# Graphs 0 to 9 apart instead of 0 to 11, and the first four expert tiles inside the last graph's turn

**Trace summary.** One profiled execution on the slowest core, in us unless ns is written; L12 is line 12 of the kernel. 1 busy time (PEld: TensorE's weight loads), 2 busy tenths in 40 slices (PEclk: granted clock), 3 DMA queues, 4 the chain that ended last, 5 costly groups with the idle time before them and its releaser, 6 DMA issues.

```text
span 503.4 us, 12202 instructions
## 1 busy us (share of the span) xinstructions
PE 435.5 (87%) x3197; PEld 367.0 (73%) x3197; DVE 396.0 (79%) x1800; ACT 332.1 (66%) x977; POOL 308.1 (61%) x336
## 2 busy tenths in 40 slices
PE   3879999999998999999976989999999999999600
PEld 2347778777676776777666879999999999989500
DVE  4334788898888989888887768689989989884764
ACT  2478888888887788878754556766657666656300
POOL 2121227676776767875755667677777777706772
PEclk9989999999999999999988899999999999999955
DMA  7633565975556755224113345666777677656422
GB/s 235 211 110 108 195 190 193 310 228 161 144 177 222 227 170 167 75 102 127 38 40 94 82 123 147 158 151 175 182 193 199 182 188 202 173 148 180 114 80 67
DMA packets 85399, 78.89 MB, mean 157 GB/s; under 512 B 10915, under 2 KB 70739, under 8 KB 84054
## 3 DMA queue, kind: packets, MB, share of 16 engines
q1 hardware_dynamic: 76566, 61.01, 42.6%
q0 software_dynamic: 8192, 16.86, 11.9%
q10 hardware_dynamic: 576, 0.26, 0.3%
HBM read 44.44 MB, written 33.65 MB: 155 GB/s over the span
## 4 chain that ended last, share of the span: by engine, by line
PE 41%; DVE 29%; ACT 13%; issue 9%; POOL 4%; DMA 2%; DVEq 1%; ACTq 0%; POOLq 0%; SPq 0%
PE bank L921 9%; PE bank L913 8%; POOL yy L572 4%; PE bank L817 4%; PE bank L795 4%; PE bank L777 3%; DVE no_edge L952 3%; DVE row_out L1016 3%; ACT relu L609 3%; PE bank L787 3%; PE bank L834 3%; DVE y L1242 2%; PE bank L907 2%; DVE w_cur L1218 2%; ACT prob L613 2%
## 5 line engine op out<-in xcount | busy, mean ns | idle before, releaser
L520 POOL DMA_INDIRECT expert_bins<-row_out,slots x128 | 136.4, 1066 | 46.8 <-issue 42.5
L572 POOL DMA_INDIRECT yy<-expert_results,slots x128 | 125.1, 978 | 55.8 <-issue 37.8
L723 ACT ACTIVATE hidT<-bank,b_cols 128x128 f32<-128x128 f32 x316 | 99.9, 371 | 41.8 <-PE bank L913 38.7
L921 PE MATMUL bank<-w_sb,hidT 128*128 x632 | 106.4, 292 | 0.1
L913 PE MATMUL bank<-xgT,w_cur 128*128 128x128 f32 x632 | 97.7, 277 | 5.3 <-ACT xgT L716 3.4
L913 PEld LDWEIGHTS bank<-xgT,w_cur 128*128 128x128 f32 x632 | 83.8, 193 | 7.2 <-ACT xgT L716 7.2
L921 PEld LDWEIGHTS bank<-w_sb,hidT 128*128 128x128 f32 x632 | 84.0, 193 | 2.9 <-issue 0.4
L795 PEld LDWEIGHTS bank<-vh,probT 128*128 128x128 f32 x512 | 64.2, 194 | 14.5 <-issue 13.9
L1242 DVE SCALAR_TENSOR_TENSOR y<-bank,xg 128x128 f32<-128x128 f32 x158 | 54.2, 344 | 24.9 <-PE bank L921 23.4
L974 DVE CUSTOM_DVE_ANT_0 prob<-bank,relu 128x512 f32<-128x512 f32 x64 | 43.4, 680 | 30.5 <-ACT relu L609 30.5
L787 PE MATMUL bank<-featT,qT 128*128 128x512 f32 x128 | 67.1, 606 | 0.0
(11 more groups left out here) (143 smaller groups left out, 752.4 us busy)
## 6 DMA issues: line engine op xcount, KB each, us to landing
adj_sb<-in_adj_dram SPq DMA_DIRECT2D x16, 1024.0 KB, 6.4
expert_bins<-xg SPq DMA_DIRECT2D x10, 1032.0 KB, 8.7
xg<-expert_bins SPq DMA_DIRECT2D x158, 64.5 KB
expert_results<-y SPq DMA_DIRECT2D x158, 64.0 KB
x_sb<-in_x_dram SPq DMA_DIRECT2D x16, 256.0 KB
out_dram<-x_sb SPq DMA_DIRECT2D x15, 256.0 KB
expert_bins<-row_out,slots POOLq DMA_INDIRECT x128
w_all<-in_L_ffn_w_dram SPq DMA_DIRECT2D x1, 2048.0 KB, 13.5
```

What stands on the lines that cost most here:

```text
L520: nc.gpsimd.indirect_dma_start(bins[u], bass.IndirectOffsetOnAxis(ap=slots[:, g, i, j:j + 1], axis=0), row_out[:, r, j, i, :], None).then_ ...
L572: nc.gpsimd.indirect_dma_start(yy[:, b, i, j * D:(j + 1) * D], None, results[0:rows, :], bass.IndirectOffsetOnAxis(ap=slots[:, g, i, j:j + 1],
L723: r = nc.scalar.activation(hidT[:, t % NB, c * P:(c + 1) * P], hidden_of(t, c), ACT.Relu, bias=b1_cols[:, bass.ds(e * FC + c, 1)])
L921: m2 = mm(out_psum(t), hidT[:, t % NB, c * P:(c + 1) * P], w2_sb[:, bass.ds((e * FC + c) * D, D)], start=False, stop=(c == FC - 1))
```

**Starting point.**

| what | value |
|---|---|
| time, median of 3 runs | 504.7 us (504.17 to 505.45) |
| time of the profiled execution | 505.3 us |
| its span | 503.4 us |
| TensorE matmul busy | 435.5 us (87%) |
| VectorE busy | 396.0 us (79%) |
| ScalarE busy | 332.1 us (66%) |
| GpSimd busy | 308.1 us (61%) |
| chain that ended last | TensorE 41%, VectorE 29%, ScalarE 13%, issue 9%, GpSimd 4% |

**Computes.**

```python
# graph attention on layernorm(x)
h = feat @ W
e = leaky_relu((h @ a_1).T + h @ a_2 + (h @ a_12) @ h.T, 0.2)
attention = softmax(where(adj > 0, e, -9e15))
x = x + elu(feat @ W_1 + (attention @ feat) @ W_2)
# routed experts on r = layernorm(x)
topk_vals, topk_idx = top_k(r @ gate_w + gate_b, 2)
expert_out = relu(r @ w1[e] + b1[e]) @ w2[e] + b2[e]      # e: the two chosen experts
z = r + sum(softmax(topk_vals) * expert_out)
x = x + layernorm(z) * gamma + beta
```

**Patch.** The first set of bins now holds graphs 0 to 9. It has 95 tiles and the second 63, where it was 111 and 47; the sum stays 158. The table that names the expert of each tile of the first set is made in turn 13, where it was turn 15. The groups of 8 tiles are counted anew so that a graph's last tile ends a group. The turn after the last graph's (turn 16, which held what is left of graphs 13, 14 and 15) is no longer a turn: TensorE, ScalarE and VectorE have a written list for it, in which the transposes and products of tiles 0 to 3 stand between the pieces of the graphs. The tiles' loop then starts at 4 (VectorE at 3). The transpose of the experts' first bias moves into turn 15, as do the first four weight copies.

```diff
-    GROUPS = ((0, 12), (12, G))
+    GROUPS = ((0, 10), (10, G))
...
-        STATS = {g: 41 + 8 * g if g < GROUPS[0][1] else 51 + 8 * g for g in range(G - 2)}
+        STATS = {g: 50 + 17 * g // 2 for g in range(G - 2)}
...
+        def group_of(t):
+
+            u = 0 if t < REAL[0] else 1
+            return (t - REAL[0] * u + 1) // PER + u * (REAL[0] // PER + 1)
+
+        def last_tile(g):
+
+            u = 0 if g < GROUPS[0][1] else 1
+            return min(8 * (g - GROUPS[u][0] + 1) + E - 1, REAL[u]) - 1 + REAL[0] * u
+
         def last_group(g):
 
-            u = 0 if g < GROUPS[0][1] else 1
-            tiles = min(8 * (g - GROUPS[u][0] + 1) + E - 1, REAL[u]) + (REAL[0] if u else 0)
-            return (tiles - 1) // PER
+            return group_of(last_tile(g))
...
# ScalarE
-            turns(body, 1)
+            turns(body, 0)
...
+            g = G - 1
+            pt_copy(g, 0)
+            x_copy(0)
+            pt_copy(g, 1)
+            x_copy(1)
+            rows_copy(g - 2)
+            act.wait_ge(s_tab_done, 1)
+            act.wait_ge(s_b1_cols, 1)
+            hidden_relu(0)
+            elu_exp(g - 1)
+            hidden_relu(1)
+            pt_copy(g, 2)
+            x_copy(2)
+            gate_weights(g - 2)
+            rows_out(g - 2)
+            hidden_relu(2)
+            pt_copy(g, 3)
+            x_copy(3)
+            hidden_relu(3)
+            elu_exp(g)
...
# TensorE
-            turns(body, 1)
+            turns(body, 0)
...
+            g, b = G - 1, (G - 1) % 2
+            prob_transposes(g, 0)
+            x_transpose(0)
+            prob_transposes(g, 1)
+            x_transpose(1)
+            rows_transposes(g - 2)
+            first(0)
+            logits(g - 2)
+            first(1)
+            prob_transposes(g, 2)
+            prob_transposes(g, 3)
+            x_transpose(2)
+            values(g, b, 0)
+            second(0)
+            first(2)
+            ranks(g - 2)
+            values(g, b, 1)
+            x_transpose(3)
+            second(1)
+            values(g, b, 2)
+            first(3)
+            values(g, b, 3)
+            second(2)
+
+            for step in range(4, NT + 2 * LAG):
...
-                if step in (5, 12):
-                    rows_transposes(G - 2 if step == 5 else G - 1)
                 if step in (7, 14):
-                    logits(G - 2 if step == 7 else G - 1)
+                    rows_transposes(g - 1 if step == 7 else g)
                 if step in (9, 16):
-                    ranks(G - 2 if step == 9 else G - 1)
+                    logits(g - 1 if step == 9 else g)
+                if step in (11, 19):
+                    ranks(g - 1 if step == 11 else g)
...
# VectorE
-            turns(body, 1)
+            turns(body, 0)
...
-            elu_parts(G - 1, (G - 1) % 2)
-            elu_sum(G - 1)
-            rows(G - 2)
-            stats(G - 1, TPG, s_bn2, s_mv2)
-            for t in range(NT):
+            g = G - 1
+            elu_parts(g - 1, 1 - g % 2)
+            for t in range(4, CA):
+                weights_copy(t)
+            gate(g - 2)
+            elu_sum(g - 1)
+            stats(g - 1, TPG, s_bn2, s_mv2)
+            inverse_sums(g)
+            out_of(0)
+            slot(g - 2)
+            weights_copy(CA)
+            out_of(1)
+            elu_parts(g, g % 2)
+            weights_copy(CA + 1)
+            out_of(2)
+            elu_sum(g)
+            rows(g - 1)
+            stats(g, TPG, s_bn2, s_mv2)
+            weights_copy(CA + 2)
+            for t in range(3, NT):
```

More of the change, by code:

```diff
@@ L342, in stored @@
         def stored(eng, q):
-            eng.wait_ge(s_st[q % SG], 16 * (q // SG * PER + min(PER, NT - q * PER)))
+            eng.wait_ge(s_st[q % SG], 16 * sum(group_of(t) <= q and group_of(t) % SG == q % SG for t in range(NT)))
         RING = [4, 5, 0, 1, 2, 3, 6, 7]
@@ L417, in _ @@
                 load_adj(g)
-                if g in (1, 3, 5, 7, 9, 11):
+                if g in (1, 3, 5, 7, 9):
                     blank(0, (g + 1) // 2)
-                if g in (8, 10, 12):
-                    blank(1, g // 2 - 4)
+                if g in (10, 11, 13, 15):
+                    blank(1, (g - 9) // 2 if g > 10 else 0)
                 if g + 2 < G:
@@ L460, in store_results @@
                 sp.wait_ge(s_y, t + 1)
-                sp.dma_start(results[pos(t) * P:(pos(t) + 1) * P, :], y[:, t % XS, :]).then_inc(s_st[t // PER % SG], 16)
+                sp.dma_start(results[pos(t) * P:(pos(t) + 1) * P, :], y[:, t % XS, :]).then_inc(s_st[group_of(t) % SG], 16)
             for n in range(NT + SD):
@@ L567, in gather_results @@
                 wait_for(pool, s_sum, g - YB + 1)
-                rows = (pos(min((q + 1) * PER, NT) - 1) + 1) * P
+                rows = (pos(max(t for t in range(NT) if group_of(t) == q)) + 1) * P
                 for i in range(TPG):
@@ L706, in body @@
                     features(k + 2)
-            turns(body, 1)
-            act.wait_ge(s_b1_cols, 1)
+            turns(body, 0)
             experts = TileNumbers(act, expert_i, E - 1)
-            experts.fetch(0)
             def x_copy(t):
@@ L729, in final_root_of @@
                 nc.scalar.activation(final_root[:, g % VB, :], final_var[:, g % VB, :], ACT.Sqrt).then_inc(s_root, 1)
-            for step in range(NT + LAG):
-                if step >= LAG:
+            g = G - 1
[18 more added lines that the diff above has]
+            elu_exp(g)
+            for step in range(4, NT + LAG):
+                if step >= LAG + 4:
                     hidden_relu(step - LAG)
@@ L736, in _ @@
                     x_copy(step)
[L737 to L743, removed]
+                if step in (8, 15):
+                    rows_copy(g - 1 if step == 8 else g)
+                if step in (10, 18):
+                    gate_weights(g - 1 if step == 10 else g)
+                    rows_out(g - 1 if step == 10 else g)
                 if step == 20:
@@ L850, in body @@
             def body(k, b, h):
[L851 to L854, removed]
                 if has(k, 1):
@@ L884, in body @@
                     queries(k + 1, 1 - b)
+                if k == G - 1:
+                    pe.wait_ge(s_late, 16 * LATE)
+                    pe.wait_ge(s_hv_sb, 2 * G)
+                    nc.tensor.transpose(bank[5][:, 0:E * FC], b1_rows[:, :], ident[0:E * FC, 0:E * FC]).then_inc(s_b1, 1)
                 if has(k, 1):
@@ L887, in body @@
                     values(k - 1, 1 - b, 3)
-            turns(body, 1)
+            turns(body, 0)
             pe.wait_ge(s_tab_done, 1)
-            pe.wait_ge(s_b1_cols, 1)
             pe.wait_ge(s_b2_sum, 16 * PARTS)
@@ L896, in _ @@
             experts.fetch(0)
-            graph_reads = {4: ((s_hv_sb, 2 * G),), 0: ((s_em, G * TPG),), 2: ((s_pte, 2 * G),), 3: ((s_pto, 2 * G),),
+            graph_reads = {4: ((s_hv_sb, 2 * G),), 5: ((s_b1_cols, 1),), 0: ((s_em, G * TPG),), 2: ((s_pte, 2 * G),), 3: ((s_pto, 2 * G),),
                            6: ((s_z, G),), 7: ((s_slot, G),)}
@@ L923, in second @@
                 m2.then_inc(s_mm2, 1)
-            for step in range(NT + 2 * LAG):
-                if 0 <= step - 2 * LAG:
+            g, b = G - 1, (G - 1) % 2
[22 more added lines that the diff above has]
+            for step in range(4, NT + 2 * LAG):
+                if step == 5:
+                    second(3)
+                if 4 <= step - 2 * LAG:
                     second(step - 2 * LAG)
                     experts.ahead(pos(step - 2 * LAG))
-                if 0 <= step - LAG < NT:
+                if 4 <= step - LAG < NT:
                     first(step - LAG)
@@ L1076, in body @@
                     elu_parts(k - 2, b)
-                if k == G:
-                    for t in range(4):
-                        weights_copy(t)
                 if has(k, 0):
@@ L1094, in body @@
                     inverse_sums(k - 1)
[L1095 to L1099, removed]
                 if has(k, 0):
@@ L1110, in body @@
                     rows(k - 2)
-                if k == G - 1:
+                if k == G - 2:
                     dve.wait_ge(s_late, 16 * LATE)
@@ L1114, in body @@
                     experts.fetch(0)
+                if k == G - 1:
+                    for t in range(4):
+                        weights_copy(t)
+                    dve.wait_ge(s_b1, 1)
+                    V.tensor_copy(b1_cols[:, :], bank[5][:, 0:E * FC]).then_inc(s_b1_cols, 1)
             def gate(g):
@@ L1239, in out_of @@
                 dve.wait_ge(s_mm2, t + 1)
-                if t % PER == 0 and t >= XS:
-                    stored(dve, (t - XS) // PER)
+                if t >= XS and (t == XS or group_of(t - XS) != group_of(t - XS - 1)):
+                    stored(dve, group_of(t - XS))
                 V.scalar_tensor_tensor(out=y[:, v, :], in0=out_psum(t), scalar=xg[:, v, D:D + 1], in1=xg[:, v, 0:D],
@@ L1307, in _ @@
                 out_of(t)
```

(10 more changed lines are left out.)

**Effect.** Run time stayed within half a per cent, up by 0.4%.

The kernel with the change took 508.16 us (median of 42 runs, 503.55 to 512.4), the kernel before 505.55 us (42 runs): a ratio of 1.004, 95% interval 1.0021 to 1.0059. It is a little slower. The ratio counts only executions up to 1.5% above their kernel's fastest, so it is smaller than that of the two medians.

What follows compares the result with a forecast made beforehand. TensorE was taken to bound the expert part, nothing to be full in the passage, and GpSimd's gathers to hold the end: 504.7 - 4.8 - 1.5 - 1.0 = 497.4 us, 8 times in 10 between 493.5 and 501.5.

Steps and rivals of the forecast that it cites:

- TensorE bounds the expert part: Expert part: TensorE busy 48.56 of 50 us, with 417 matmuls, about ten to a tile, so 1.20 us a tile.
- four tiles fit into 6.5 us of unused room: Passage from graphs to tiles, 260 to 275 us: four tiles of 1.20 us fill unused TensorE time, gaining 4.8 us.
- a clock that falls less gives 1.5 us more: Passage from graphs to tiles: TensorE waits less for graph 13's chain, so its granted clock falls less, gaining 1.5 us.
- the gathers of six graphs run as one chain: GpSimd at the end: chain begins 21.6 us earlier, lasts 20.6 us longer, gaining 1.0 us; the tiles' shift carries through whole.
- The 1.0 us for the sets: End of the kernel: 1.0 us gained from the gather chain beginning at tile 117 where it was tile 135.
- the loads that leave the passage: Passage: the first set's rows are in their bins two turns earlier, so their loads no longer stand there; no separate size.
- The way to the slower side: Woven order: TensorE waits for VectorE's gate and elu at more places, clock falls again, about 507 us; slower by over 0.3%: 0.07.

**Why the prediction was wrong.**

The main cause of the measured 0.4%: the weave (the written list that puts tiles 0 to 3 between the pieces of the last graph's turn) moves TensorE's idle time from before the tiles into the first tiles of the loop, and in most executions TensorE then has the half clock for longer than before. The mean granted clock was 0.9555 with the change (44 executions) and 0.9605 before (25 executions). With repeated products put into TensorE's waits of the passage, and nothing else changed, the clock stayed at 1.00 through the passage and the kernel took 500.33 us, a ratio of 0.9859 to the kernel before, where the change has 1.004.

In the prediction's own terms, the weave was to give 4.8 + 1.5 = 6.3 us and the new sets 1.0 us. Measured one by one, the new sets (graphs 0 to 9 apart, nothing woven) gave 4.7 us, and the weave on top of them cost 5.4 us. Point by point:

- That TensorE bounds the expert part and a tile costs 1.20 us held. From tile 19 to tile 117 the change took (428.17 - 312.36) / 98 = 1.18 us a tile.
- That four tiles fit into 6.5 us of unused room and 4.8 us are gained failed behind tile 3. The first tiles did come sooner, tile 0 by 9.1 us, but tile 19 came 2.5 us later. This step read one stretch, up to 275 us, and took its room for a gain that lasts. VectorE still had the gate and slot work of graphs 14 and 15 to do behind tile 3, and TensorE ran ahead into it: a tile's transpose needs the bank of a tile seven earlier, whose result VectorE writes in turn with that work. In the trace of the change TensorE was idle for 5.1 of 14 us from 276 to 290 us (2.5 us before) and then ran at a clock of 0.50 from 290 to beyond 296 us and again around 308 us. Part of the lead was mere order too: from tile 3 to tile 4 it fell from 7.8 to 3.7 us, as graph 14's gate now stands between these two and stood before tile 2.
- That a clock that falls less gives 1.5 us more, since TensorE has fewer waits, is the step that failed outright. Waits became fewer up to 276 us and more behind, and the mean clock fell from 0.9605 to 0.9555. The span goes with it: 13 executions of the change with a clock of 0.958 or more had a mean span of 503.2 us, less than the 504.3 us of the 21 such executions of the kernel before, and the 31 others had 507.1 us. The traced execution belongs to the first kind: over the passage from 256 to 330 us it has the same clock as the trace before, 0.93, only its falls lie later, and the two traces end alike. So the loss has to be read from the clocks of the others, and from an execution at 0.954 of a nearly equal kernel (only the bias copied earlier), which shows four falls in the passage instead of two and a clock of 0.88 there. No trace of the change itself at such a clock was taken.
- That the gathers of six graphs run as one chain, which begins 21.6 us sooner and lasts 20.6 us longer, was right in its mechanism. The chain began 20.2 us sooner (433.93 against 454.14) and lasted 61.3 us for 40.9, 20.4 us longer, so that the 1.0 us expected from it came out at -0.2 us. With 12 of these gathers left out the kernel took 501.37 us, 6.3 us less than the change beside it, so the chain does hold the end. It carries the shift of tile 117, which was nothing (428.17 against 427.86 us), and drops the 5.6 us that the last tile gained.
- The 1.0 us for the sets was too small. The new sets without the weave took 502.25 us beside 506.95 us before, 4.7 us less. The prediction named the loads that leave the passage but gave them no price; in the trace with the sets alone the result of tile 0 comes 2.2 us sooner (276.76 against 278.92 us). The gathers end 1.2 us sooner in that trace, near the forecast; the rest goes with a higher mean clock (0.9637) at least in part, and was not taken apart further.

How much of this is the clock can be estimated from the change's own executions: between the two kinds (mean clocks 0.9613 and 0.9531) the span differs by 3.9 us, about 4.7 us for each 0.01 of clock. At that rate the 0.0050 between the change and the kernel before is worth 2.4 us, which is the whole measured loss (508.16 - 505.55 = 2.6 us). The 0.0071 between the change, run once more (0.9566), and the sets alone (0.9637) is worth about 3.4 of the 5.4 us; the rest would be the waits themselves, which no run shows apart from the clock. Why some executions of one kernel fall more often than others stays open.

The way to the slower side that the prediction named, TensorE waiting for VectorE at more places, the clock falling again, about 507 us, is what came, at 508.16 us. Its chance was put at 0.07, because the sum looked at the room that the weave fills and not at the waits that the tiles meet next.

The Trainium skill, "TensorE: Matmul & The Clock Gate", section "A second HAM failure mode: psum-queue depth-cycling", says that a kernel cycling through PSUM banks can leave TensorE idle in small pieces between groups of matmuls, so that the clock swings between full and half. The trace agrees: the longest waits ahead of the fall at 290 us are 1.38, 1.47 and 1.25 us long, and the second of them is for a bank. The same page of the Trainium skill, section "HAM oscillation — how this bites in real kernels", tells the fall by single long idle gaps. Here the longest wait that the trace shows in the change's passage from 262.1 to 312 us was 1.65 us, and the clock fell twice.

**What to carry to other kernels.**

Filling an idle stretch of an engine that works in its program's order is a gain only if the engine doesn't meet the same waits a little later; read the stretch behind the one that is filled, and follow a tile well past it, before counting. Where TensorE waits often in small pieces, count the half clock as a cost of its own: repeats of a product whose result is already right, put ahead of a known wait, can be worth more than the work they add, if they stand in the waits (500.33 us) and not in every tile of the passage (507.28 us). When executions of one kernel spread, look at their mean clock before trusting one trace.

**What the runs showed of the hardware.**

About 4 us between executions of one and the same kernel, the change, went with the half clock: spans of 503.2 us on average at a mean clock of 0.958 or more, and 507.1 us below. In the trace of the change TensorE's clock fell to half (1.2 GHz) twice between 262.1 and 312 us, though no wait there was longer than 1.65 us. TensorE did more and the kernel got faster: with some 6 us of repeated products in its waits the mean clock of the executions rose from 0.9555 (44 executions) to 0.972 (4 executions), and the time fell by 7.8 us.
